# Multi-query attention: split queries turned by DMA transposes instead of PE transposes and ScalarE copies

## What was changed

The job `T` is gone from TensorE and ScalarE. SyncE issues two DMA transposes for each query tile as soon as GpSimd has split it and the previous row's scores with that tile are made, and they write `qT` directly; one semaphore for each tile position counts them. The order of heads that `T` gave by where it put each transpose is now given by ScalarE, which writes `qraw` and `qsq` in that order as it takes the queries out of PSUM.

```diff
+        q_turned = [sem(f"q_turned{t}") for t in range(NQ)]
...
-        opening += [("K", 0, 0, 0), ("K", 0, 0, 1)] + [("T", 0, t, c) for t in range(2) for c in range(2)]
+        opening += [("K", 0, 0, 0), ("K", 0, 0, 1)]
...
-            late[g + 8] += both("T", b, 4)
-            early[g + 10] += both("T", b, 5)
-            early[g + 13] += both("T", b, 6)
-            early[g + 18] += both("T", b, 7)
...
-                early[1] += both("T", 0, 2)
...
-                early[3] += both("T", 0, 3)
...
-                for t in range(4):
-                    early[g + 32 + t] += both("T", b + 1, t)
...
+        def wait_turned(eng, b, t):
+            eng.wait_ge(q_turned[t], 32 * (b + 1))
...
+                for b, t in tiles:
+                    sp.wait_ge(s["q_split"], tile_of[b, t] + 1)
+                    if b > 0:
+                        sp.wait_ge(s["s_made"], 2 * last_pair[b - 1, t] + 2)
+                    for c in range(2):
+                        heads = slice(HB * c, HB * c + HB)
+                        sp.dma_start_transpose(qT[:, t, heads, :], q2[:, t % 2, heads].rearrange("p h c d -> p (h c d)"))\
+                          .then_inc(q_turned[t], 16)
...
-                        act.activation(qraw[:, t, heads, :].rearrange("p h d -> p (h d)"), bank, ACT.Copy)
-                        act.activation(qsq[:, heads, :].rearrange("p h d -> p (h d)"), bank, ACT.Square)\
-                           .then_inc(s["px_act"], 1)
-                    else:
-                        act.activation(qT[:, t, HB * c:HB * c + HB, :].rearrange("p h q -> p (h q)"), bank.bitcast(F16),
-                                       ACT.Copy).then_inc(s["px_act"], 1)
+
+                        by_parity = lambda v: v.rearrange("p (r i) d -> p i r d", r=2)
+                        pairs_of = bank.rearrange("p (i r d) -> p i r d", r=2, d=DH)
+                        act.activation(by_parity(qraw[:, t, heads, :]), pairs_of, ACT.Copy)
+                        act.activation(by_parity(qsq[:, heads, :]), pairs_of, ACT.Square).then_inc(s["px_act"], 1)
...
-                        wait_made(dve, ("T",) + tiles[n - 2] + (1,))
+                        wait_turned(dve, *tiles[n - 2])
...
-                    elif kind == "T":
-                        pe.wait_ge(s["q_split"], tile_of[b, t] + 1)
-                        for j in range(HB):
-                            at = j // 2 + 4 * (j % 2)
-                            ins = pe.transpose(bank.bitcast(F16)[:, bass.ts(at, P)],
-                                               q2[:, t % 2, HB * c + j].rearrange("p c d -> p (c d)"), identh[:])
...
-                        wait_taken(pe, ("T", b, qt, 1))
+                        wait_turned(pe, b, qt)
```

## The program it belongs to

```python
x = x + _L0_attn_b_ref(_layernorm(x), g1, Wq, Wkv, Wout, g2)

def _L0_attn_b_ref(x, g1, Wq, Wkv, Wout, g2):
    xn = layernorm(x, g1)
    q = xn @ Wq.T                                  # 16 heads x 64
    k, v = split(xn @ Wkv.T)                       # one head of 64 each
    q, k = l2norm(q * 16.0) * 4.0, l2norm(k) * 4.0
    sim = jnp.einsum('bhid,bjd->bhij', q, k)       # causal mask, then softmax
    out = jnp.einsum('bhij,bjd->bhid', softmax(masked(sim)), v)
    return layernorm(merge_heads(out) @ Wout.T, g2)
```

## Where the time went without the edit

| | before |
|---|---|
| median of 3 runs | 3007.55 us (3004.88 to 3016.77) |
| profiled execution, its time | 3010.34 us |
| profiled execution, its span | 3008.6 us |
| mean granted TensorE clock | 0.899 |
| TensorE busy in the span | 2395.2 us (80%) |
| VectorE busy | 2019.2 us (67%) |
| ScalarE busy | 1491.7 us (50%) |
| GpSimd busy | 943.9 us (31%) |

### Its profile

One profiled execution on the slowest core, in us unless ns is written; L12 is line 12 of the kernel. 1 busy time (PEld: TensorE's weight loads), 2 busy tenths in 40 slices (PEclk: granted clock), 3 DMA queues, 4 the chain that ended last, 5 costly groups with the idle time before them and its releaser, 6 DMA issues. The chain is left out here.

```text
span 3008.6 us, 42088 instructions
## 1 busy us (share of the span) xinstructions
PE 2395.2 (80%) x15767; PEld 1166.5 (39%) x15808; DVE 2019.2 (67%) x3897; ACT 1491.7 (50%) x1959; POOL 943.9 (31%) x852
## 2 busy tenths in 40 slices
PE   6887589999999997667654882799999999864785
PEld 2332334344444443445543660122223222254564
DVE  7999567767776776543672225799989999577221
ACT  6775166556556453112332221477777778741221
POOL 4655010101100110000164664471432600145566
PEclk8999699999999999798776995799999999976897
DMA  3000000000000000000013432203040030001443
GB/s 111 1 0 0 17 1 1 1 1 1 1 1 1 1 1 2 3 0 0 17 36 98 78 52 58 53 12 68 12 71 12 16 68 15 16 25 35 111 77 62
DMA packets 179551, 85.25 MB, mean 28 GB/s; under 512 B 110424, under 2 KB 171488, under 8 KB 179296
## 3 DMA queue, kind: packets, MB, share of 16 engines
q1 hardware_dynamic: 152224, 63.54, 9.1%
q0 software_dynamic: 27136, 19.15, 4.5%
HBM read 28.10 MB, written 31.49 MB: 20 GB/s over the span
## 5 line engine op out<-in xcount | busy, mean ns | idle before, releaser
L2554 DVE TENSOR_REDUCE full_mxh<-full_p 128x1 f32<-128x512 f32 x1024 | 624.1, 683 | 62.8 <-PE full_p L2642 62.4
L2485 ACT ACTIVATE full_PT<-full_p 128x1024 f32<-128x1024 f32 x512 | 524.6, 1025 | 202.8 <-PE full_p L2654 195.4
L2642 PE MATMUL full_p<-full_KT,full_QT 48*128 48x512 bf16 x1024 | 365.5, 402 | 27.4 <-issue 18.7
L1068 DVE TENSOR_TENSOR mqa_sums<-mqa_sums,mqa_pT 128x1024 f32<-128x1024 f32 x224 | 309.0, 1420 | 59.5 <-ACT mqa_pT L978 47.1
L2671 PE MATMUL full_pO<-full_PT,full_V 128*9 128x256 f32 x4096 | 322.9, 388 | 24.3 <-POOLq L2387 15.5
L2654 PE MATMUL full_p<-full_QM,full_KT 64*128 64x512 bf16 x1024 | 315.7, 389 | 18.8 <-DMA full_QM<-full_Q 18.7
L978 ACT ACTIVATE mqa_pT<-mqa_pS 128x1024 f32<-128x1024 f32 x224 | 220.9, 1023 | 178.7 <-PE mqa_pS L1233 134.8
L1684 POOL DMA_INDIRECT sums<-moe_y,moe_place x160 | 249.6, 1560 | 157.4 <-DVE moe_y L1979 109.3
L1233 PE MATMUL mqa_pS<-mqa_qT,mqa_kT 128*128 128x512 f16 x1152 | 278.5, 380 | 0.0
L886 POOL TENSOR_TENSOR mqa_q<-mqa_qn,mqa_q 128x1024 f16<-128x1024 f32 x32 | 76.4, 2386 | 637.3 <-DVE mqa_q L1044 637.3
L1777 ACT ACTIVATE moe_QKV<-moe_ps 128x512 f32<-128x512 f32 (+1 forms) x192 | 99.1, 526 | 304.5 <-PE moe_ps L2130 303.0
(11 more groups left out here) (427 smaller groups left out, 3881.0 us busy)
## 6 DMA issues: line engine op xcount, KB each, us to landing
moe_rows<-rows_in SPq DMA_DIRECT2D x16, 660.0 KB, 6.7
moe_W<-in_moe_w SPq DMA_DIRECT2D x32, 256.0 KB, 3.2
rows_in<-zeros SPq DMA_DIRECT2D x20, 264.0 KB, 4.9
sums<-X SPq DMA_DIRECT2D x8, 512.0 KB, 6.5
sums<-moe_y,moe_place POOLq DMA_INDIRECT x160, 3.3
X<-in_x SPq DMA_DIRECT2D x4, 512.0 KB, 6.2
rows_in<-moe_X,moe_slot_in POOLq DMA_INDIRECT x128, 2.3
X<-sums SPq DMA_DIRECT2D x4, 512.0 KB, 5.1
```

What stands on the lines that cost most here:

```text
L1068: dve.tensor_tensor(total, total, exps(g, half), ALU.add).then_inc(s["summed"], 1)
L2485: act.activation(PT[:, j % 4, :], p2[:, 2 * (j % 2):2 * (j % 2) + 2, :].rearrange("p a c -> p (a c)"), ACT.Exp).then_inc(s["exped"], 1)
L2554: dve.tensor_reduce(mxh[:, u % 2, j // 2, 1 - j % 2, half:half + 1], bank_of(key), AX.X, ALU.max)\
L2642: pe.matmul(bank_of(key), QT[rows, b % 2, pr, bass.ts(qt, P)], KT[rows, b % 2, pr, bass.ts(half, 512)], start=True, stop=True).then_inc(s[ ...
```

## Expected

TensorE was taken to bound the attention stage: 29 to 35 us of its time plus 0 to 5 of waits, less 0 to 4 of new waits and some idle time, about 33 of 3,007.5, gave 2,974 us (2,960 to 2,990).

## Timing with the edit

New time over old: 0.9919, so faster.

| | before | after |
|---|---|---|
| median | 3013.52 us (3004.88 to 3016.77, 5 runs) | 2985.86 us (2982.89 to 2993.37, 5 runs) |
| ratio to before, 95% interval | | 0.9919 (0.9897 to 0.9941) |
| profiled execution's span | 3008.6 us | 2984.1 us |
| TensorE busy | 2395.2 us | 2363.5 us |
| ScalarE busy | 1491.7 us | 1433.4 us |

A forecast was written before the change was run, and what follows sets the result against it.

The forecast's parts named there:

- TensorE sets the pace, ScalarE's copies count for nothing: Multi-query attention, about 400 to 1,180 us: TensorE busy 96%; ScalarE's 62.1 us of copies overlap it, counted as nothing themselves.
- 0 to 5 us that were allowed for shorter waits: Multi-query attention: gain of 0 to 5 us from shorter waits for PSUM banks once ScalarE's copies go.
- The DMA transposes hide: Multi-query attention: tiles turned about 4 to 6 us after GpSimd's split, three or more pairs of 5.4 us before use.
- ScalarE's reordered reads cost what they did: Multi-query attention: ScalarE's reordered reads of the query banks should cost what they cost before, so no change in time.
- 29 to 35 us of TensorE's time, less 0 to 4 us of new waits and of idle time behind ScalarE or VectorE, come off the path: Multi-query attention: of 34.9 us of PE transposes, 29 to 35 count, less 0 to 4 of new waits and some idle time.
- Reading TensorE's share over windows of 100 us: Multi-query attention: TensorE busy 96% of each 100 us at full clock, VectorE near 70%, ScalarE near 60%.
- The range: Whole kernel: 2,960 to 2,990 us around the forecast of 2,974 us.
- The opening: Start of multi-query attention: DMA landing is close only here, where it also replaces transposes and copies in line; no separate size.

## Review

### Why the prediction was right, and where its sum was off

The forecast was 2,974 us (2,960 to 2,990), some 33 us faster; measured were 2985.86 us, 27.7 us under the median of before, or about 24 by the ratio 0.9919. The direction and the mechanism held. The cause of the gain is TensorE's time: with the 512 PE transposes alone put back as dead work, next to the DMA transposes, the time from the first to the last copy of a tile's output (the stretch) returned from 751.5 to 770.1 us, where the kernel before has 771.2. Point by point:

- *TensorE sets the pace, ScalarE's copies count for nothing.* Right for most of the stage. 64 dead copies on ScalarE, 64.0 us of its busy time, 58 of them within the stretch, left it at 751.55 us. The 0 to 5 us that were allowed for shorter waits came to 1.1 us (771.2 less 770.1), net of whatever the DMA transposes cost.
- *The DMA transposes hide.* Right. They land in 3.0 to 4.3 us, 3.2 in the middle, where 3.3 to 3.4 was read from the later attention stage; the list of waits has none that is put down to a DMA. The Trainium skill's page "SBUF — State Buffer", section "Who interferes with whom", states that DMA never contends with a compute engine; the trace agrees, with the score matmuls at a median of 379 ns before and after.
- *ScalarE's reordered reads cost what they did.* Right: the copy of the query banks has a median of 598 ns in both traces.
- *29 to 35 us of TensorE's time, less 0 to 4 us of new waits and of idle time behind ScalarE or VectorE, come off the path.* This is the step that failed, in its sizes. A tile's transposes were worth 0.84 to 0.90 us where TensorE sets the pace; at 0.89 us, their median, all 32 tiles make 28.5 us, just under the lower bound of 29. For the 29 tiles turned within the stretch it makes 25.8 us; 19.6 came. The missing 6.2 us, for which and for new waits together at most 4 were allowed, went where TensorE has to wait for VectorE. At the ends of three rows VectorE scales four tiles in four pairs (a pair is one query tile scored against one key tile) and is busy 28.95 of 29.20 us before the change, 28.93 of 29.10 after it, so half of the twelve tiles' transposes lay in waits of TensorE: 1.8 us came for four tiles. With VectorE's and GpSimd's work on these tiles cut to one head of 16 in both kernels it was 3.57 us, so this costs 5.3 us in three rows (three times 3.57 less 1.8). One tile in the last row gave nothing, 0.9 short: in the changed kernel's timeline TensorE waits 0.85 us there for VectorE's last sum of the tile before, which it does neither in the kernel before nor with the PE transposes put back. That is read from the traces; no run takes VectorE's work away there.
- *Reading TensorE's share over windows of 100 us.* That is how these 6.2 us were overlooked: 96% in a window that holds a row's end does not show the 29 us in which VectorE is at 99%. TensorE's own share does not show them either, as it is busy for 27.7 of the 29.2 us there before the change.
- *The range.* It held partly because it was wider than the sum: the terms allowed 25 to 40 us of gain, and about 24 came, of which some 3 lie in later stages, as said below.
- *The opening.* The first scores begin 2.9 us earlier (396.7 us for 399.6), as TensorE need not wait for PE transposes and copies. But they run slower, as the windows of the kernel before at its first scores show,

```profile
399.60:401.60 2.00, 1.95 (x13) 0.94 (x12) 1.17 (x2) 1.83 (x3) 0.72 (x1) 1.00 0.00 0
```

and those of the kernel after:

```profile
396.70:398.70 2.00, 1.98 (x5) 0.73 (x6) 1.73 (x9) 0.00 (x0) 0.00 (x0) 0.50 0.29 53
398.70:400.70 2.00, 2.00 (x6) 0.76 (x5) 1.61 (x2) 1.02 (x1) 0.28 (x1) 0.50 0.00 0
```

  The granted clock is 1.00 (2.4 GHz) before and 0.50 (1.2 GHz) after: before, the PE transposes filled TensorE's time ahead of the scores. With the PE transposes put back the scores start at 1.00 again. So 1.9 us were left at the first copy of an output, though the transposes of three tiles are gone ahead of it. Even that is not sure: in eight traces this copy starts between 408.5 and 413.0 us, with either opening on both sides.
- *The rest.* The spans of the two traces differ by 24.5 us: 19.6 in the stretch, 1.9 ahead of it, and 3.0 in later stages. From the last copy to the first scores of the next attention it took 81.7 us before and 78.9 after, but 81.9 to 85.3 us in the six other kernels, whatever their transposes; so that part is not put down to the change.

### What to carry to other kernels

Work that is taken off the engine that sets the pace is worth its time only where that engine sets it: split the stage at marks that both traces have, one for each unit of work, and look for the stretches in which another engine is at 99%, since what lies there can already be hidden in part (half of it here). A transpose of two-byte data from SBUF to SBUF by DMA is a good exchange for one on a busy TensorE, provided that the schedule has a few microseconds between the making of the data and its use (3.2 us to land here). Work put back as dead work, one engine at a time, tells cheaply which of the two removed parts was the gain: here, between the first and the last mark, 18.6 us for TensorE's transposes (35 us of busy time in the whole stage), and nothing for ScalarE's copies (64 us).

### What the runs showed of the hardware

VectorE's additions of 128 x 1024 f32 slow down when GpSimd works beside them. In the groups of VectorE at the end of the first row, from 571 to 601 us, after:

```profile
L1071 DVE TENSOR_TENSOR mqa_sums<-mqa_sums,mqa_pT 128x1024 f32<-128x1024 f32 x13 | 22.6, 1788 | 0.0
```

and in the same window of the changed kernel with GpSimd's and VectorE's work on these tiles cut to one head:

```profile
L1073 DVE TENSOR_TENSOR mqa_sums<-mqa_sums,mqa_pT 128x1024 f32<-128x1024 f32 x14 | 16.6, 1221 | 5.4 <-ACT mqa_pT L982 5.4
```

1,788 ns in the mean against 1,221; single ones there reach 3,156 ns, where none is over 1,226 ns with the work cut. GpSimd's splits there are longer too, up to 3.05 us where the median of all is 2.13. So a part of VectorE's backlog is not its own work. The Trainium skill's page "SBUF — State Buffer", section "Who interferes with whom", states that a VectorE instruction with two SBUF inputs contends with a GpSimd instruction that reads SBUF, and that the order of issue decides which of two such instructions is held up; these rows agree that they contend, as both inputs of the sums lie in SBUF and GpSimd's split reads two tiles there.

The clock that TensorE is granted can rise at another moment in the same work. In the feed-forward layer after the attention, 20 to 30 us after its first load is issued (1200.1 us before, 1178.6 us after), the windows show for the kernel before

```profile
1220.10:1230.10 10.00, 10.00 (x31) 6.33 (x30) 5.89 (x19) 1.20 (x2) 0.00 (x0) 0.50 0.00 1
```

and for the kernel after

```profile
1198.60:1208.60 10.00, 8.64 (x44) 5.13 (x42) 8.34 (x27) 1.79 (x3) 0.00 (x0) 0.96 0.00 1
```

though nothing was changed there: 0.50 (1.2 GHz) against 0.96, which is nearly all at 2.4 GHz. In the 10 us ahead of these windows both kernels have 0.50, with TensorE busy for 6.14 us before and for 5.97 us after. A difference of 2 or 3 us outside the changed stage is therefore not to be put down to a change from one trace of each kernel.
